# A DMA-bound gather-matmul kernel: the output laid out and stored in groups of eight batches instead of four, in a ring of 24 batches

## Chip, core and metric

The kernel runs on one core of one Trainium2 chip. The metric is the device time of one execution in microseconds (us), the median of the runs; lower is better. Engines are called as the profile calls them: PE (TensorE), PEld (its weight loads), DVE (VectorE), ACT (ScalarE), POOL (GpSimd) and SP (SyncE, which issues nearly all DMAs here). DMA is the work of the core's 16 DMA engines.

## What is computed

Two conditioned residual layers, one after the other, on x of 128 batches x 128 channels x 1024 positions in float32 (64 MiB):

```python
def reference(x, itok_B_1_198, itok_B_0_7, fside_8xS_0, L0_cond_weights, L1_cond_weights):
    # w0: 200 tables of 128 x 128, w1: 8 tables of 128 x 128, bias: 8 x 128
    x = x + einsum('bct,bcd->bdt', x, w0[itok_B_1_198])
    x = x + einsum('bct,bcd->bdt', x, w1[itok_B_0_7]) + bias[itok_B_0_7][:, :, None]
    return x
```

Each batch picks its own w0 and w1. Since (I + w1)(I + w0) = (I + w1) w0 + (I + w1), the kernel forms one 128 x 128 matrix M per batch, out = M x + bias, and streams x through it once.

## The kernel before, in words

**Layout.** The host lays x out as 32 *quads* of four batches, [32, 128, 4, 1024], so that one partition's share of a quad is one row of 16 KB in HBM; out has the same layout. On the chip, `xy` is a ring of 8 *pairs* of batches (RING = 8, line 30), 16 batches or four quads; a result overwrites its x in place, and the ring is stored and loaded again quad by quad, in 8 rounds.

**Weights.** `w0_home` has a place for the w0 table of every batch. A table is loaded for a batch only if no earlier batch had the same condition word (`load_w0`, lines 138 to 145, a conditional DMA per batch); the first 16 batches are loaded without that test (`load_w0_first`). Each table is 128 rows of 512 B, 64 KB. POOL copies a pair's two tables and its two (I + w1) tables with bias into `w0_pick` and `j_pick` (`pick`, lines 231 to 246), which have one slot per pair of the ring.

**Compute, per pair s.** PE forms the two products (I + w1) w0 in PSUM (`product`, line 291), DVE adds I + w1 into `m_sb` (line 374), PE multiplies M with x, a batch as two halves of 512 columns (`results`, line 310), DVE adds the bias to the left half and writes it to `xy` (line 382), ACT does the same with the right half (line 406). The product of the next pair stands between the two batches of a pair.

**Order of the transfers.** SP's stream is written out by hand and sets the order on the one queue that carries the data. It starts with the w1 block, two pair loads, and then, per quad, four w0 tables and the next quad of x (lines 176 to 184). Quads 0 and 1 of the first round are stored by pairs (lines 188 to 194), all others as quads. The loop (lines 203 to 209) repeats one step per quad:

```python
load_w0_of(*after)                                # four conditional table loads
store_quad(r + (q - AHEAD) // QUADS, (q - AHEAD) % QUADS)   # waits for its results
load_quad_again(*now)                             # waits until the store before has landed
```

So a load is issued when the quad that was in its place has been stored, and by then one further store is already in the queue. The last quad is loaded as a pair and four halves of 256 KB, and stored so (lines 211 to 225, and ACT's lines 417 to 421). POOL's pick of a pair waits until the quad that held its slot has been stored (line 276) and its tables have landed (line 234).

Of the kernel before, what the change touches and what calls it, by code (L numbers as in the profile page):

```python
# [7 lines left out]
ALU = mybir.AluOpType  # L8
# [3 lines left out]
def conditioned_residual_kernel(nc, x, cond, w0_t, w1_bias, out):  # L12
# [11 lines left out]
    NQ, C, QB, T = x.shape  # L24
    B = NQ * QB
# [4 lines left out]
    RING = 8  # L30
    QUAD = QB // PAIR
    QUADS = RING // QUAD
# [7 lines left out]
    AHEAD = QUADS - 1  # L40
    BY_PAIR = 2
    assert QUADS == 4 and QUAD == 2 and PAIRS % RING == 0 and HALF <= 512 and RING % MB == 0 and ROUND_B % YB == 0

    with ExitStack() as ctx:
# [10 lines left out]
        w0_pick = sb("w0_pick", [C, RING, PAIR, D])  # L55

        j_all = sb("j_all", [C, N1, D + 1])
        j_pick = sb("j_pick", [C, RING, PAIR, D + 1])
        m_sb = sb("m_sb", [C, RING, PAIR, D])
# [28 lines left out]
        stored = [sem(f"stored{q}") for q in range(QUADS)]  # L88
# [15 lines left out]
        def slots(q):  # L104
            return xy[:, q * QUAD:(q + 1) * QUAD, :, :].rearrange("c s k t -> c (s k t)")

# [6 lines left out]
        def stored_once(r, q):  # L113

            return r * 16 + (16 if q < BY_PAIR else 0)

# [3 lines left out]
        def _(sp):  # L120
# [26 lines left out]
            def load_quad(r, q):  # L147
                sp.dma_start(slots(q), quad_of(x, r, q)).then_inc(x_loaded[q], 16)  # L148

            def load_pair(n, s, loaded):  # L150
                sp.dma_start(xy[:, s, :, :].rearrange("c k t -> c (k t)"), pair_of(x, n, s)).then_inc(loaded, 16)  # L151
# [7 lines left out]
            def store_quad(r, q):  # L159

                wait_out(r, q * QUAD + QUAD - 1)
                sp.dma_start(quad_of(out, r, q), slots(q)).then_inc(stored[q], 16)  # L162

            def store_pair(r, s):
                wait_out(r, s)
                sp.dma_start(pair_of(out, r * QUADS + s // QUAD, s), xy[:, s, :, :].rearrange("c k t -> c (k t)"))\
                  .then_inc(stored[s // QUAD], 16)

            def load_quad_again(r, q):
                sp.wait_ge(stored[q], stored_once(r, q))  # L170
                load_quad(r, q)
# [9 lines left out]
            for q in range(QUADS):  # L181
                load_w0_first(q)
                if q < QUADS - 1:
                    load_quad(0, q + 1)
# [3 lines left out]
            load_w0(1, 0)  # L188
            store_pair(0, 0)
            load_w0(1, 1)  # L190
            store_pair(0, 1)
            load_w0(1, 2)
            store_pair(0, 2)
            store_pair(0, 3)
            load_quad_again(1, 0)
            load_w0(1, 3)
            store_quad(0, 2)
            load_quad_again(1, 1)
            load_w0_of(1, 2)
            store_quad(0, 3)  # L200
            load_quad_again(1, 2)
# [9 lines left out]
            store_quad(ROUNDS - 1, 0)  # L211
            sp.wait_ge(stored[QUADS - 1], stored_once(ROUNDS - 1, QUADS - 1))
            load_pair(NQ - 1, LAST - 1, x_loaded[QUADS - 1])
            for k in range(PAIR):
                for h in range(2):
                    sp.dma_start(xy[:, LAST, k, half(h)], x[NQ - 1, :, QB - PAIR + k, half(h)])\
                      .then_inc(last_x_loaded[2 * k + h], 16)
            for q in range(1, QUADS - 1):
                store_quad(ROUNDS - 1, q)
            store_pair(ROUNDS - 1, LAST - 1)  # L220
            for k in range(PAIR):

                b = LAST * PAIR + k
                sp.wait_ge(left_out[b % YB], (ROUNDS - 1) * (ROUND_B // YB) + b // YB + 1)
                sp.dma_start(out[NQ - 1, :, QB - PAIR + k, half(0)], xy[:, LAST, k, half(0)]).then_inc(last_stored, 16)
# [4 lines left out]
        def _(pool):  # L230
            def pick(r, s):


                pool.wait_ge(w0_loaded[s], r * (PAIR * 16) + PAIR * 16)
                _, words = nc.values_load_multi_w_load_instructions(
                    pick_words[0:1, bass.ds(r * ROUND_B + s * PAIR, PAIR), :].rearrange("o b f -> o (b f)"),
                    engines=(mybir.EngineType.Pool,),
                    skip_runtime_bounds_check_because="each word is checked against its own range below")
                for k in range(PAIR):
                    home = nc.s_assert_within(words[2 * k], 0, B - 1)  # L240
                    i = nc.s_assert_within(words[2 * k + 1], 0, N1 - 1)
                    nc.gpsimd.tensor_copy(w0_pick[:, s, k, :],  # L242
                                          w0_home[:, bass.ds(home, 1), :].rearrange("k b c -> k (b c)"))
                    last = nc.gpsimd.tensor_copy(  # L244
                        j_pick[:, s, k, :], j_all[:, bass.ds(i, 1), :].rearrange("c n d -> c (n d)"))
                last.then_inc(picked, 1)

            def pick_first(s):


                _, words = nc.values_load_multi_w_load_instructions(
                    cond_words[0:1, 1, s * PAIR:(s + 1) * PAIR], engines=(mybir.EngineType.Pool,),
                    skip_runtime_bounds_check_because="each word is checked against its own range below")
                for k in range(PAIR):
                    i = nc.s_assert_within(words[k], 0, N1 - 1)
                    last = nc.gpsimd.tensor_copy(  # L256
                        j_pick[:, s, k, :], j_all[:, bass.ds(i, 1), :].rearrange("c n d -> c (n d)"))
                last.then_inc(picked, 1)
# [14 lines left out]
            with pool.Fori(1, ROUNDS) as r:  # L273
                for s in range(RING):

                    pool.wait_ge(stored[s // QUAD], stored_once(r, s // QUAD))
                    pick(r, s)

        @block.tensor
        def _(pe):  # L280
            def product(r, s, first=False):
# [7 lines left out]
                for k in range(PAIR):  # L289
                    w0_of_k = w0_home[:, s * PAIR + k, :] if first else w0_pick[:, s, k, :]  # L290
                    last = nc.tensor.matmul(m_ps[:, s % MB, k * D:(k + 1) * D], w0_of_k,  # L291
                                            j_pick[:, s, k, 0:D], start=True, stop=True)
                last.then_inc(product_ready, 1)

            def results(r, s, k, first=False, last=False):

                b = s * PAIR + k
                if k == 0:
                    if first and s < QUAD:
                        pe.wait_ge(pair_loaded[s], 16)  # L300
                    elif not last:
                        pe.wait_ge(x_loaded[s // QUAD], r * 16 + (16 if s >= QUAD else 0))
                    pe.wait_ge(m_ready[s % MB], r * (RING // MB) + (s // MB + 1))
                for h in range(2):
                    if last:
                        pe.wait_ge(last_x_loaded[2 * k + h], 16)
# [3 lines left out]
                    nc.tensor.matmul(y_ps[:, b % YB, h, :], m_sb[:, s, k, :], xy[:, s, k, half(h)],  # L310
# [19 lines left out]
            with pe.Fori(1, ROUNDS) as r:  # L330
# [3 lines left out]
                for s in range(1, RING):  # L334
                    results(r, s - 1, 0)
                    product(r, s)
                    results(r, s - 1, 1)
            for k in range(PAIR):
                results(ROUNDS - 1, LAST, k, last=True)

        @block.vector
        def _(dve):
# [27 lines left out]
            def sum_m(r, s):  # L370
# [3 lines left out]
                nc.vector.tensor_tensor(m_sb[:, s, :, :],  # L374
                                        m_ps[:, s % MB, 0:PAIR * D].rearrange("c (k d) -> c k d", k=PAIR),
                                        j_pick[:, s, :, 0:D], ALU.add).then_inc(m_ready[s % MB], 1)

            def left(r, s, k):
# [3 lines left out]
                nc.vector.tensor_scalar(xy[:, s, k, half(0)], y_ps[:, b % YB, 0, :], j_pick[:, s, k, D:D + 1], None,  # L382
# [4 lines left out]
            with dve.Fori(0, ROUNDS - 1) as r:  # L387
# [4 lines left out]
            for s in range(RING):  # L392
                left(ROUNDS - 1, s, 0)
                if s < LAST:
                    sum_m(ROUNDS - 1, s + 1)
                left(ROUNDS - 1, s, 1)

        @block.scalar
        def _(act):
            def right(r, s, k):  # L400

                b = s * PAIR + k
                if k == 0:
# [3 lines left out]
                                     bias=j_pick[:, s, k, D:D + 1]).then_inc(right_out[b % YB], 1)  # L407

            act.dma_start(cond_words[:].rearrange("o f b -> o (f b)"), cond).then_inc(cond_loaded, 16)
            with act.Fori(0, ROUNDS - 1) as r:  # L410
# [3 lines left out]
            for s in range(RING - 1):  # L414
                for k in range(PAIR):
                    right(ROUNDS - 1, s, k)
            for k in range(PAIR):
                b = LAST * PAIR + k
                right(ROUNDS - 1, LAST, k)
                act.wait_ge(right_out[b % YB], (ROUNDS - 1) * (ROUND_B // YB) + b // YB + 1)  # L420
                act.dma_start(out[NQ - 1, :, QB - PAIR + k, half(1)], xy[:, LAST, k, half(1)]).then_inc(last_stored, 16)
            for q in range(QUADS):

                act.wait_ge(stored[q], stored_once(ROUNDS, q))
# [25 lines left out]
```

## Time and profile before

| | us |
|---|---|
| median of 3 runs | 343.14 (342.82 to 343.14) |
| the profiled execution's own time | 343.0 |
| its span, first to last instruction | 341.2 |
| PE busy | 272.9 (80%) |
| DVE busy | 126.3 (37%) |
| ACT busy | 97.0 (28%) |
| POOL busy | 65.8 (19%) |

The profile takes one execution apart. Busy times are those of an engine's instructions; a DMA share is the mean busy share of the 16 DMA engines. In the slices, each of 40 equal parts of the span has a digit of tenths (9 is 90% or more). In the chain of waits, the last instruction is followed back to what released it, and so on to the start. "SPq" is SP's own queue of instructions, DMA issues among them. L148 is line 148 of the kernel.

### The profile page before, as it was taken

How to read it: one execution, taken by the hardware profiler on the slowest of the kernel's cores; microseconds unless marked ns; L12 is line 12 of the kernel's file. 1: busy time of each engine (PE TensorE's matmuls, PEld its weight loads, DVE VectorE, ACT ScalarE, POOL GpSimd, SP SyncE). 2: the span in 40 equal slices, each digit the busy share in tenths (PEclk: the TensorE clock that was granted, in tenths of full speed). 3: DMA queues.
4: the chain of work that ended last, by engine and by line, in shares of the span. 5: the costliest groups of instructions: out<-in, count | busy, mean ns of one | idle time of the engine just before them, and what ended most of it. 6: DMA issues, size and time to landing. Idle time of an engine off the chain costs nothing.

```text
span 341.2 us, 4867 instructions
## 1 busy us (share of the span) xinstructions
PE 272.9 (80%) x774; PEld 131.8 (39%) x774; DVE 126.3 (37%) x202; ACT 97.0 (28%) x135; POOL 65.8 (19%) x249
## 2 busy tenths in 40 slices
PE   1799997678777798786997977889697987978980
PEld 1355443334333354343443433444343443434430
DVE  3145543343333334243442433434243432424440
ACT  1033352232322224132241324313143321323330
POOL 2400311131122211222111222121222111222000
PEclk9999999999999979799897999979799997989996
DMA  7999999999999999999999999999999999999993
GB/s 304 417 409 396 422 430 419 413 423 421 432 434 423 426 422 414 431 424 423 427 427 423 431 430 426 427 421 426 433 426 430 427 429 426 425 426 424 413 387 137
DMA packets 24058, 140.80 MB, mean 413 GB/s; under 512 B 2673, under 2 KB 14322, under 8 KB 15474
## 3 DMA queue, kind: packets, MB, share of 16 engines
q1 hardware_dynamic: 23760, 140.20, 98.7%
q10 hardware_dynamic: 290, 0.53, 0.4%
q14 instruction: 7, 0.06, 0.0%
q8 instruction: 1, 0.02, 0.0%
HBM read 76.03 MB, written 67.11 MB: 419 GB/s over the span
## 4 chain that ended last, share of the span: by engine, by line
DMA 61%; SPq 16%; PE 13%; issue 7%; ACT 0%; DVE 0%; DVEq 0%
DMA out<-xy 54%; PE y_ps L310 11%; SPq L129 9%; SPq L123 5%; DMA xy<-x 4%; DMA w_home<-w_t 2%; PE m_ps L291 2%; SPq L148 2%; ACT xy L406 0%; SPq L162 0%; SPq L151 0%; SPq L203 0%; SPq L156 0%; PE home_ps L324 0%; SPq L176 0%
## 5 line engine op out<-in xcount | busy, mean ns | idle before, releaser
L310 PE MATMUL y_ps<-xy,m_sb 128*128 128x512 f32 x512 | 251.4, 627 | 49.2 <-DMA xy<-x 48.2
L310 PEld LDWEIGHTS y_ps<-xy,m_sb 128*128 128x128 f32 x512 | 94.6, 200 | 155.1 <-issue 155.1
L406 ACT ACTIVATE xy<-y_ps,j_pick 128x512 f32<-128x512 f32 x128 | 88.0, 687 | 227.4 <-PE y_ps L310 227.4
L382 DVE TENSOR_SCALAR xy<-y_ps,j_pick 128x512 f32<-128x512 f32 x128 | 96.1, 751 | 147.9 <-PE y_ps L310 147.9
L242 POOL COPY w_pick<-w_home 128x128 f32 x112 | 33.2, 296 | 238.3 <-issue 238.3
L291 PEld LDWEIGHTS m_ps<-j_pick,w_pick 128*128 128x128 f32 x224 | 35.7, 200 | 30.2 <-issue 29.7
L374 DVE TENSOR_TENSOR m_sb<-m_ps,j_pick 128x256 f32<-128x256 f32 x64 | 27.2, 425 | 47.7 <-PE m_ps L291 46.1
L291 PE MATMUL m_ps<-j_pick,w_pick 128*128 128x128 f32 x224 | 34.9, 279 | 0.0
L244 POOL COPY j_pick<-j_all 128x129 f32 x112 | 33.4, 298 | 0.1
L291 PE MATMUL m_ps<-j_pick,w_home 128*128 128x128 f32 x32 | 5.9, 315 | 6.6 <-DMA w_home<-w_t 6.6
L406 ACT ACT_TABLE_LOAD x7 | 9.0, 1283 | 7.5 <-POOL j_pick L256 7.4
L291 PEld LDWEIGHTS m_ps<-j_pick,w_home 128*128 128x128 f32 x32 | 5.7, 225 | 10.6 <-POOL j_pick L256 7.2
L256 POOL COPY j_pick<-j_all 128x129 f32 x16 | 4.8, 298 | 9.9 <-issue 9.5
L316 PE MATMUL cond_ps<-cond_row,ones 1*128 1x128 f32 x2 | 0.8, 482 | 2.4 <-DVE cond_row L345 2.4
L365 DVE TENSOR_TENSOR load_words<-home_ps,batch_less_b 1x128 int32<-1x128 f32 x1 | 0.3, 280 | 5.0 <-PE home_ps L324 5.0
L348 DVE TENSOR_TENSOR j_all<-j_all,eye 128x1024 f32<-128x1024 f32 x1 | 1.2, 1226 | 1.9 <-DMA j_all<-w_bias 1.9
L316 PEld LDWEIGHTS cond_ps<-cond_row,ones 1*128 1x128 f32 x2 | 0.5, 305 | 2.4 <-issue 2.4
L345 DVE CAST cond_row<-cond_words 1x128 f32<-1x128 int32 x1 | 0.2, 215 | 2.1 <-DMA cond_words<-cond 2.1
L324 PE MATMUL home_ps<-eye,home_less_b 128*1 128x128 f32 x2 | 0.6, 394 | 0.0
L317 PEld LDWEIGHTS cond_ps<-ones,cond_row 1*128 1x128 f32 x2 | 0.5, 328 | 0.0
L317 PE MATMUL cond_ps<-ones,cond_row 1*128 1x1 f32 x2 | 0.4, 277 | 0.0
L355 DVE TENSOR_SCALAR same<-cond_ps,cond_col 128x128 f32<-128x128 f32 x1 | 0.4, 351 | 0.0
(16 smaller groups left out, 2.8 us busy)
## 6 DMA issues: line engine op xcount, KB each, us to landing
xy<-x SPq DMA_DIRECT2D x30, 2048.0 KB, 15.1
out<-xy SPq DMA_DIRECT2D x29, 2048.0 KB, 15.0
w_home<-w_t SPq DMA_DIRECT2D x128, 64.0 KB
out<-xy SPq DMA_DIRECT2D x5, 1024.0 KB, 9.7
xy<-x SPq DMA_DIRECT2D x3, 1024.0 KB, 7.7
xy<-x SPq DMA_DIRECT2D x4, 256.0 KB, 13.4
j_all<-w_bias SPq DMA_DIRECT2D x1, 516.0 KB, 3.4
out<-xy SPq DMA_DIRECT2D x2, 256.0 KB, 4.7
```

Of the source, the lines that this page charges most:

```text
L123: return nc.values_load_multi_w_load_instructions(words, engines=(mybir.EngineType.SP,), min_val=0, max_val=N0 - 1, skip_runtime_bounds_ch ...
L129: sp.dma_start(w0_home[:, bass.ds(b, 1), :].rearrange("k b c -> k (b c)"), w0_t[bass.ds(i, 1), :, :].rearrange("n k c -> (n k) c"), cond=n ...
L148: sp.dma_start(slots(q), quad_of(x, r, q)).then_inc(x_loaded[q], 16)
L242: nc.gpsimd.tensor_copy(w0_pick[:, s, k, :], w0_home[:, bass.ds(home, 1), :].rearrange("k b c -> k (b c)"))
L244: last = nc.gpsimd.tensor_copy(j_pick[:, s, k, :], j_all[:, bass.ds(i, 1), :].rearrange("c n d -> c (n d)"))
L256: last = nc.gpsimd.tensor_copy(j_pick[:, s, k, :], j_all[:, bass.ds(i, 1), :].rearrange("c n d -> c (n d)"))
L291: last = nc.tensor.matmul(m_ps[:, s % MB, k * D:(k + 1) * D], w0_of_k, j_pick[:, s, k, 0:D], start=True, stop=True)
L310: nc.tensor.matmul(y_ps[:, b % YB, h, :], m_sb[:, s, k, :], xy[:, s, k, half(h)], start=True, stop=True).then_inc(y_ready, 1)
L316: nc.tensor.matmul(cond0_ps[:, 0:B], ones[:], cond0_row[:], start=True, stop=True)
L374: nc.vector.tensor_tensor(m_sb[:, s, :, :], m_ps[:, s % MB, 0:PAIR * D].rearrange("c (k d) -> c k d", k=PAIR), j_pick[:, s, :, 0:D], ALU.a ...
L382: nc.vector.tensor_scalar(xy[:, s, k, half(0)], y_ps[:, b % YB, 0, :], j_pick[:, s, k, D:D + 1], None, ALU.add).then_inc(left_out[b % YB], 1)
L406: nc.scalar.activation(xy[:, s, k, half(1)], y_ps[:, b % YB, 1, :], ACT.Identity, bias=j_pick[:, s, k, D:D + 1]).then_inc(right_out[b % YB ...
```

## The change

`out` is laid out as 16 groups of eight batches, [16, 128, 8, 1024], so that one partition's share of a group is a row of 32 KB. x keeps its layout, and loads stay in quads. The ring `xy` grows from 8 to 12 pairs (24 batches, three *eights*, six quads); there are 5 full rounds and a tail of four pairs. Stores: batches 1 to 24 by pairs, batches 25 to 32 by two halves of a group, then eleven groups whole, and the last group as a half, a pair and four halves of a batch. In the loop, a step issues the tables of a quad, the store of the eight before, the tables of the next quad, waits until the eight in its place has been stored, and loads two quads. `w0_pick`, `j_pick` and `m_sb` get PB = 4 slots instead of 8, and POOL's pick waits until the results of the pair four earlier are out (`wait_free`) instead of for a store. The first 24 batches' tables, not the first 16, are loaded without the test.

The diff, cut to its core:

```diff
-    RING = 8
     QUAD = QB // PAIR
+    EIGHT = EB // PAIR
+    EIGHTS = 3
+    RING = EIGHTS * EIGHT
...
+    PB = 4
+    TAIL = PAIRS - ROUNDS * RING
+    END = TAIL - 1
...
-        w0_pick = sb("w0_pick", [C, RING, PAIR, D])
+        w0_pick = sb("w0_pick", [C, PB, PAIR, D])
...
-        def stored_once(r, q):
-            return r * 16 + (16 if q < BY_PAIR else 0)
+        def stored_once(r, e):
+            return EIGHT * 16 + r * 16 + (16 if e == 0 else 0)
...
+            def store_eight(r, e):
+                wait_out(r, e * EIGHT + EIGHT - 1)
+                sp.dma_start(eight_of(out, r, e), slots(e * EIGHT, EIGHT)).then_inc(stored[e], 16)
+
+            def store_part(r, s, pairs):
+                wait_out(r, s + pairs - 1)
+                e = s // EIGHT
+                sp.dma_start(part_of(out, r * EIGHTS + e, s % EIGHT, pairs), slots(s, pairs)).then_inc(stored[e], 16)
+
+            def step(r, e):
+                load_w0_of(r, 2 * e)
+                store_eight(*((r - 1, e + 1) if e + 1 < EIGHTS else (r, 0)))
+                load_w0_of(r, 2 * e + 1)
+                sp.wait_ge(stored[e], stored_once(r - 1, e))
+                load_quad(r, 2 * e)
+                load_quad(r, 2 * e + 1)
...
             sp.wait_ge(home_ready, 4)
...
+            load_w0_of(1, 0)
+            for s in range(EIGHT + QUAD):
+                store_part(0, s, 1)
+            sp.wait_ge(stored[0], EIGHT * 16)
+            load_quad(1, 0)
+            load_w0_of(1, 1)
+            for s in range(EIGHT + QUAD, 2 * EIGHT):
+                store_part(0, s, 1)
+            load_quad(1, 1)
+            load_w0_of(1, 2)
+            for s in range(2 * EIGHT, 2 * EIGHT + QUAD):
+                store_part(0, s, 1)
+            sp.wait_ge(stored[1], EIGHT * 16)
+            load_quad(1, 2)
             load_w0_of(1, 3)
-            with sp.Fori(1, ROUNDS - 1) as r:
-                for q in range(QUADS - 1, 2 * QUADS - 1):
-                    now = (r + q // QUADS, q % QUADS)
-                    after = (r + (q + 1) // QUADS, (q + 1) % QUADS)
-                    load_w0_of(*after)
-                    store_quad(r + (q - AHEAD) // QUADS, (q - AHEAD) % QUADS)
-                    load_quad_again(*now)
+            for s in range(2 * EIGHT + QUAD, RING):
+                store_part(0, s, 1)
+            load_quad(1, 3)
+            load_w0_of(1, 4)
+            store_part(1, 0, QUAD)
+            sp.wait_ge(stored[2], EIGHT * 16)
+            load_quad(1, 4)
+            load_w0_of(1, 5)
+            store_part(1, QUAD, QUAD)
+            load_quad(1, 5)
+            with sp.Fori(2, ROUNDS) as r:
+                for e in range(EIGHTS):
+                    step(r, e)
+
+            load_w0_of(ROUNDS, 0)
+            store_eight(ROUNDS - 1, 1)
+            load_w0_of(ROUNDS, 1)
+            sp.wait_ge(stored[0], stored_once(ROUNDS - 1, 0))
+            load_quad(ROUNDS, 0)
+            load_pair(NQ - 1, END - 1, last_pair_loaded)
...
+            store_eight(ROUNDS - 1, 2)
+            store_part(ROUNDS, 0, QUAD)
+            store_part(ROUNDS, END - 1, 1)
...
+            def wait_free(r, s):
+                n, behind = (r, s - PB) if s >= PB else (r - 1, s - PB + RING)
+                for k in range(PAIR):
+                    b = behind * PAIR + k
+                    pool.wait_ge(left_out[b % YB], n * (ROUND_B // YB) + (b // YB + 1))
+                    pool.wait_ge(right_out[b % YB], n * (ROUND_B // YB) + (b // YB + 1))
...
-                    pool.wait_ge(stored[s // QUAD], stored_once(r, s // QUAD))
                     pick(r, s)
...
-    QB = 4
+    EB, QB = 8, 4
...
-    out = nc.dram_tensor("out", x_quads.shape, mybir.dt.from_np(x.dtype), kind="ExternalOutput").ap()
+    out = nc.dram_tensor("out", (B // EB, C, EB, T), mybir.dt.from_np(x.dtype), kind="ExternalOutput").ap()
```

The other lines follow from these: PE, DVE and ACT index the shallower buffers with s % PB, their loops run over 12 pairs, and their last part covers the four pairs of the tail.

## Rows read from the trace of the kernel before

**Rows 1.** The page's 40 slices of the span (DMA in tenths).
```profile
DMA  7999999999999999999999999999999999999993
GB/s 304 417 409 396 422 430 419 413 423 421 432 434 423 426 422 414 431 424 423 427 427 423 431 430 426 427 421 426 433 426 430 427 429 426 425 426 424 413 387 137
```
**Rows 2.** DMA packets and queues (packets, MB, share of 16 engines), HBM traffic.
```profile
DMA packets 24058, 140.80 MB, mean 413 GB/s; under 512 B 2673, under 2 KB 14322, under 8 KB 15474
q1 hardware_dynamic: 23760, 140.20, 98.7%
q14 instruction: 7, 0.06, 0.0%
HBM read 76.03 MB, written 67.11 MB: 419 GB/s over the span
```
**Rows 3.** The chain that ended last, shares of the span by engine.
```profile
DMA 61%; SPq 16%; PE 13%; issue 7%; ACT 0%; DVE 0%; DVEq 0%
```
**Rows 4.** Windows: PE, PEld, DVE, ACT, POOL busy, clock, DMA share, GB/s.
```profile
20.00:40.00 20.00, 20.00 (x63) 10.03 (x62) 9.86 (x16) 7.07 (x11) 2.14 (x8) 1.00 1.04 412
60.00:300.00 240.00, 197.13 (x557) 94.18 (x556) 89.45 (x140) 70.35 (x98) 50.04 (x187) 0.95 1.01 426
324.00:325.00 1.00, 1.00 (x4) 0.45 (x3) 0.29 (x1) 0.09 (x1) 0.00 (x0) 1.00 0.22 90
333.00:335.00 2.00, 0.00 (x0) 0.00 (x0) 0.00 (x0) 0.00 (x0) 0.00 (x0) 1.00 1.03 386
336.00:341.20 5.20, 0.00 (x0) 0.00 (x0) 0.00 (x0) 0.00 (x0) 0.00 (x0) 0.50 0.06 25
```
**Rows 5.** DMA issues by line (KB each, median us from issue to landing).
```profile
xy<-x SPq DMA_DIRECT2D x30, 2048.0 KB, 15.1
out<-xy SPq DMA_DIRECT2D x29, 2048.0 KB, 15.0
out<-xy SPq DMA_DIRECT2D x5, 1024.0 KB, 9.7
...
out<-xy SPq DMA_DIRECT2D x2, 256.0 KB, 4.7
```
**Rows 6.** The chain in order of time, start phase (start us, us, what).
```profile
12.73 3.75 PE y_ps L310 x4
...
21.63 3.44 PE y_ps L310 x8
...
25.51 3.44 PE y_ps L310 x8
```
**Rows 7.** SP's queue: its longest wait (total, times, longest); the chain at a loop branch.
```profile
SPq L148 <- DMA out<-xy: 101.5, 25, 5.0
...
218.54 0.22 issue
```
**Rows 8.** PE's timeline from 304 us, ACT's group, granted clock at 305 us.
```profile
304.83 3.62 PE L310 MATMUL y_ps<-xy,m_sb 128*128 128x512 f32 x4 [2.43 <-DMA xy<-x]
312.61 1.88 PE L310 MATMUL y_ps<-xy,m_sb 128*128 128x512 f32 x4
315.36 1.96 PE L310 MATMUL y_ps<-xy,m_sb 128*128 128x512 f32 x4 [0.88 <-DMA xy<-x]
321.48 1.88 PE L310 MATMUL y_ps<-xy,m_sb 128*128 128x512 f32 x4
...
L406 ACT ACTIVATE xy<-y_ps,j_pick 128x512 f32<-128x512 f32 x128 | 88.0, 687 | 227.4 <-PE y_ps L310 227.4
...
305.00:306.00 1.00, 1.00 (x2) 0.48 (x3) 0.00 (x0) 0.00 (x0) 0.00 (x0) 0.50 0.99 426
```
**Rows 9.** POOL: timeline of two pairs' picks, its costliest register line.
```profile
199.10 0.30 POOL L242 COPY w_pick<-w_home 128x128 f32 x1 [6.70 <-issue]
201.56 0.30 POOL L242 COPY w_pick<-w_home 128x128 f32 x1 [1.21 <-issue]
...
L240 POOLq FUSED_REGOPS  x112: 152/152/157, 34.8 to 313.8; - x112
```

More of the change, by code:

```diff
@@ L24, in conditioned_residual_kernel @@
     NQ, C, QB, T = x.shape
+    NE, _, EB, _ = out.shape
     B = NQ * QB
@@ L87, in conditioned_residual_kernel @@
         w0_loaded = [sem(f"w0_loaded{s}") for s in range(RING)]
-        stored = [sem(f"stored{q}") for q in range(QUADS)]
+        stored = [sem(f"stored{e}") for e in range(EIGHTS)]
+        last_pair_loaded = sem("last_pair_loaded")
         last_x_loaded = [sem(f"last_x_loaded{n}") for n in range(2 * PAIR)]
@@ L111, in pair_of, with eight_of, part_of, last_out @@
             return t[n, :, (s % QUAD) * PAIR:(s % QUAD + 1) * PAIR, :].rearrange("c k t -> c (k t)")
-        def stored_once(r, q):
-            return r * 16 + (16 if q < BY_PAIR else 0)
+        def eight_of(t, r, e):
+            return t[bass.ds(r * EIGHTS + e, 1), :, :, :].rearrange("n c k t -> (n c) (k t)")
+        def part_of(t, n, s, pairs):
+            return t[n, :, s * PAIR:(s + pairs) * PAIR, :].rearrange("c k t -> c (k t)")
+        def stored_once(r, e):
+            return EIGHT * 16 + r * 16 + (16 if e == 0 else 0)
+        def last_out(k, h):
+            return out[NE - 1, :, EB - PAIR + k, half(h)]
         block = ctx.enter_context(nc.Block())
@@ L217, in _ @@
                       .then_inc(last_x_loaded[2 * k + h], 16)
[L218 to L220 removed]
+            store_eight(ROUNDS - 1, 2)
+            store_part(ROUNDS, 0, QUAD)
+            store_part(ROUNDS, END - 1, 1)
             for k in range(PAIR):
[L223 to L225 removed]
+                b = END * PAIR + k
+                sp.wait_ge(left_out[b % YB], ROUNDS * (ROUND_B // YB) + b // YB + 1)
+                sp.dma_start(last_out(k, 0), xy[:, END, k, half(0)]).then_inc(last_stored, 16)
@@ L274, in _ @@
                 for s in range(RING):
-                    pool.wait_ge(stored[s // QUAD], stored_once(r, s // QUAD))
                     pick(r, s)
+            for s in range(TAIL):
+                pick(ROUNDS, s)
         @block.tensor
@@ L298, in results @@
                 if k == 0:
-                    if first and s < QUAD:
+                    if last and s >= QUAD:
+                        if s < END:
+                            pe.wait_ge(last_pair_loaded, 16)
+                    elif first and s < QUAD:
                         pe.wait_ge(pair_loaded[s], 16)
-                    elif not last:
+                    else:
                         pe.wait_ge(x_loaded[s // QUAD], r * 16 + (16 if s >= QUAD else 0))
@@ L304, in results @@
                 for h in range(2):
-                    if last:
+                    if last and s == END:
                         pe.wait_ge(last_x_loaded[2 * k + h], 16)
@@ L337, in _ @@
                     results(r, s - 1, 1)
+            results(ROUNDS - 1, LAST, 0)
+            product(ROUNDS, 0)
+            results(ROUNDS - 1, LAST, 1)
+            for s in range(1, TAIL):
+                results(ROUNDS, s - 1, 0, last=True)
+                product(ROUNDS, s)
+                results(ROUNDS, s - 1, 1, last=True)
             for k in range(PAIR):
-                results(ROUNDS - 1, LAST, k, last=True)
+                results(ROUNDS, END, k, last=True)
         @block.vector
@@ L391, in _ @@
                     left(r, s, 1)
[L392 to L396, printed above, removed]
+            for s in range(TAIL):
+                left(ROUNDS, s, 0)
+                if s < END:
+                    sum_m(ROUNDS, s + 1)
+                left(ROUNDS, s, 1)
         @block.scalar
@@ L413, in _ @@
                         right(r, s, k)
-            for s in range(RING - 1):
+            for s in range(END):
                 for k in range(PAIR):
-                    right(ROUNDS - 1, s, k)
+                    right(ROUNDS, s, k)
             for k in range(PAIR):
[L418 to L424, printed above, removed]
+                b = END * PAIR + k
+                right(ROUNDS, END, k)
+                act.wait_ge(right_out[b % YB], ROUNDS * (ROUND_B // YB) + b // YB + 1)
+                act.dma_start(last_out(k, 1), xy[:, END, k, half(1)]).then_inc(last_stored, 16)
+            for e in range(EIGHTS):
+                act.wait_ge(stored[e], stored_once(ROUNDS - 1, e) + (32 if e == 0 else 0))
 def kernel(x, itok_B_1_198, itok_B_0_7, fside_8xS_0, L0_cond_weights, L1_cond_weights):
```

74 lines of the change are left out of this document (25 added, 49 removed).

## The prediction, made before the changed kernel ran

> **What bounds the kernel now.** I read the slices first. From the second slice to the last but one the DMA engines stand at 9 tenths or more, at 387 to 434 GB/s [rows 1]. The queue table shows who fills them: one hardware queue takes 98.7% of the sixteen engines' span, and 143.14 MB cross HBM [rows 2]. The chain of waits says the same: 61% of the span is DMA, PE 13% [rows 3]. Then the windows, stage by stage: in the loop, 60 to 300 us, the DMA share is 1.01 at 426 GB/s (a share can pass 1 because neighbouring packets overlap slightly in the records) and PE is busy 197 of 240 us [rows 4]. So nothing that only shortens a wait can pay there; only bytes, packets, or time in which a DMA engine has no work.
>
> The same view shows the end: from 336 us to the close the DMA share is 0.06 at 25 GB/s [rows 4]. One sixteenth is 0.0625: a single DMA engine, at its usual rate (426/16 = 27 GB/s), works some 5 us after the fifteen others are done. I infer that each engine carries a fixed share of every transfer, so that the kernel ends when this one has moved its share. The second at 324 us with share 0.22 [rows 4] is a pause of the others: twelve or so are idle, it need not be.
>
> **The base.** The profiled execution took 343.0 us for a span of 341.2, so 1.8 us lie around the span; the median of the runs is 343.14, 0.14 above it. Runs spread over 0.3 us; about 0.2% (0.7 us) is what a measurement of this kernel can tell from no change.
>
> **The change, part by part.**
>
> *Fewer, longer rows.* Before, stores write 29 x 128 rows of 16 KB, 5 x 128 of 8 KB and 4 x 128 of 2 KB (two halves from SP, two from ACT) [rows 5], 4,864 rows. After, batches 1 to 24 go by pairs (12 stores, rows of 8 KB), the next eight by two stores of 16 KB rows, eleven groups of eight in rows of 32 KB, the last group as a quad, a pair and four halves: 13 x 128 + 3 x 128 + 11 x 128 + 4 x 128 = 3,968 rows. That is 896 fewer, 56 per engine. Loads keep their 30 quads, 3 pairs and 4 halves. Packets of 8 KB and more number 24058 - 15474 = 8584 [rows 2], and loads and stores before have 7552 + 1024 = 8576 rows of 8 or 16 KB: one packet per row, so far. What does a packet cost beyond its bytes? The 2 KB rows run last, at 333 to 335 us: 386 GB/s, or 16 x 2048 / 386 = 85 ns per packet; 16 KB rows at the loop's 426 take 615 ns [rows 4]. A line through both has 9 ns per packet; that is an upper end, as engines begin to run out of work there. Gain: 56 x 9 ns = 0.5 us at most. If a 32 KB row is moved as two packets, the eleven stores gain nothing and the extra pair stores show: 5,376 packets, 32 more per engine, a loss of 0.3 us. As every row so far is one packet I take a gain of 0.3 and keep -0.5 to +0.3.
>
> *One more table load.* The first ring's weights are loaded without the need test: 24 batches instead of 16. The page has 14322 - 2673 = 11649 packets between 512 B and 2 KB [rows 2], or 91 loads of 128 rows. Among batches 17 to 24 the inputs repeat one condition (56, batches 16 and 21), so 92: 64 KB, 4 KB per engine at 27 GB/s plus 8 packets of up to 9 ns, +0.2 us.
>
> *Fewer turns between loads and stores.* Per eight batches four transfers alternate; after, one store stands against two loads in a row. The loop's 426 against the best slice's 434 GB/s [rows 1, 4] is 240 x 8/434 = 4.4 us in all. Some 75 table loads in or near the loop, each 8 packets of 9 ns per engine longer than its bytes, make 5.4, so nothing need be left for turns: 0, with -2.2 (half of 4.4) kept as a rival.
>
> *The start.* PE goes on producing a pair every 3.9 us from 12.7 us [rows 6], while the queue now has 24 batches of loads, 12.6 MB, with 1.6 MB of tables and the 0.5 MB block: at 412 GB/s [rows 4] to about 38 us. By then five or six pairs are stored into the queue, 13 us more, to 50. The first reload waits for four of them, at about 48, with two pair stores still behind it. No engine runs dry: 0.
>
> *The loop's waits.* SP waits 101.5 us for stores to land [rows 7]: that is back-pressure of a full queue. Before, three transfers of 2 MB are outstanding (15 us from issue to landing [rows 5]). After, when a load waits for a 4 MB store, behind that store stand two quad loads and, if issued, the next store. A store of eight is issued when its last pair is out. From the landing of its last quad load at t, the queue still holds the previous store and two loads, 8.4 MB, 19.7 us. PE needs 8.0 us per quad (315.4 to 323.4), and 9.7 (304.8 to 314.5) where it comes out of 2.4 us of idle and the granted clock is 0.50, the 1.2 GHz level [rows 8]; the first quad landed 4.9 us earlier: 9.7 + 8.0 - 4.9 + 0.7 for ACT's last activation [rows 8] = t + 13.5. Cover left: 6.2 us, so 0. Behind the waiting store on SP are four table loads and the next two quad loads; those are 20 us from being needed.
>
> *POOL's new waits.* A pick now waits until the pair four earlier is out, where before it waited for a store. A pair of picks takes 2.5 us with its word load [rows 9], and PE needs them some 2.5 pairs, 9.7 us, after that release: hidden by 7 us. If it were not, PE would stall, and PE has 43 of 240 us free. DVE and ACT work unchanged. Shallower weight buffers cost nothing by the same cover.
>
> *The end.* The last load is followed by the 4 MB store, then 2 MB, 1 MB and halves, 8.4 MB of queue against 11 us of PE work; the pause at 324 us goes. If the last engine shared it, -0.8 us; I take 0.
>
> Sum against the profiled execution: 343.0 - 0.3 + 0.2 = 342.9, and with the 0.14 to the median **343.0 us**: no change. Its own ends: -0.5 - 0.8 below, +0.3 + 0.2 above, so 341.9 to 343.6.
>
> **Rivals.**
>
> *A, the loops are fetched anew (slower).* Bodies grow from 8 to 12 pairs; POOL executes 155 instructions per round now, counted over its lines, of which one stands in [rows 9], and about 300 with four more waits per pair. Instruction fetches are DMA packets too: 7 on their queue, 0.06 MB, 8.6 KB each [rows 2], 0.32 us at 27 GB/s. If every one of four rounds fetched four such packets on the engine that ends last, 16 x 0.32 = +5.1: 348.1. It decides from the point where a body no longer stays on the engine. Against: at the loop's branches now SP idles 0.22 us, no fetch [rows 7]; on any other DMA engine the 5 us it ends earlier swallow it. The Trainium skill (Runtime: NRT & Kernel Launch, Instruction fetch mechanics) says most engines hold two blocks of 256 instructions, and that a branch back out of them waits for a fetch; by that POOL's body still fits unless it straddles three blocks. Chance 0.10.
>
> *B, writes spread worse (slower).* The sixteen engines' rows lie twice as far apart in HBM. The trace has stores at one pitch only, so the price is bounded by the slowest store stretch, 386 against 426 GB/s [rows 4]: 46.1 MB in 32 KB rows would take 108 us x (426/386 - 1) = +11 us, 354. With no row between, I take a third, 347. Against: rows of 2 to 16 KB differ by no more than their packets. The Trainium skill (DMA: Bandwidth & Descriptors, Latency and other measured facts) has power-of-two pitches slow down, 207 GB/s at 512 KiB against 214 full, 103 at 4 MiB; it gives none at 16 or 32 KB, and no run here shows one. By its first step an estimate would be +3.7. Chance 0.06.
>
> *C, a store is issued late (slower).* If PE took over 19.7 us from the last landing, each microsecond more is lost in up to twelve groups: 3 us, +36, 379. It takes both quads and more at the 1.2 GHz level; the rows show it for one batch after an idle (3.62 against 1.96 us) [rows 8]. Chance 0.04.
>
> *D, turns cost (faster).* Half of the 4.4 us: 340.8. For it: slices differ. Against: table packets account for it. Chance 0.18.
>
> That the 32 KB rows are cut in two is inside the forecast (343.5).
>
> **How the numbers follow.** Forecast 0.62, A 0.10, B 0.06, C 0.04, D 0.18. The range 340.8 to 345.0 holds the forecast's ends, D, and the lighter forms of A and B; outside lie C and most of A and B. D gives faster 0.18, the forecast with its ends within 0.2% gives same 0.60 and 0.02 faster; A, B and C slower 0.20.
>
> **What would show it.** Packets of 8 KB and more fall by some 900 if 32 KB is one packet. The loop's rate stays 423 to 430 GB/s with share 1.0 (D: over 430; B: below 415). A single engine still closes the span, share 0.06 for about 5 us; a longer tail speaks for A, with more packets on the instruction queue. A share under 0.9 anywhere between 10 and 330 us speaks for C and would make the forecast wrong.

## The result, and the profile after

The changed kernel takes 348.12 us (347.38 to 348.44) against 342.98 (342.68 to 343.14) for the kernel before on the same chip: ratio 1.0152, 95% interval 1.0133 to 1.0172, so **5 us slower**, outside the predicted range of 340.8 to 345.0. The profiled execution took 348.36 us, its span is 346.6; before, 343.0 and 341.2.

The page of the changed kernel: the slices that answer to [rows 1], then the packets and queues of [rows 2] and the chain of [rows 3].

```profile
DMA  7999999999999999999999999999999989999976
GB/s 304 419 401 407 401 420 415 432 426 419 421 421 438 418 423 433 410 433 419 437 435 384 432 400 447 375 424 439 404 441 407 396 368 391 422 395 406 448 316 238
DMA packets 23199, 140.92 MB, mean 407 GB/s; under 512 B 2577, under 2 KB 14354, under 8 KB 15506
...
q1 hardware_dynamic: 22896, 140.26, 98.3%
...
q8 instruction: 3, 0.05, 0.1%
q14 instruction: 10, 0.08, 0.1%
HBM read 76.03 MB, written 67.11 MB: 413 GB/s over the span
...
DMA 49%; PE 34%; SPq 9%; issue 4%; ACT 1%; DVE 0%; DVEq 0%
```

The bytes are the same. From the twenty-second slice on, slices of 368 to 400 GB/s appear where before nearly all stood above 420; and a third of the chain is now PE, where it was 13%.

Windows of the changed kernel (columns as in [rows 4]):

```profile
140.00:180.00 40.00, 32.23 (x86) 15.73 (x85) 13.72 (x22) 9.62 (x14) 8.03 (x30) 0.87 1.01 423
220.00:260.00 40.00, 32.82 (x93) 15.83 (x92) 14.66 (x23) 12.12 (x17) 8.57 (x32) 0.92 1.01 416
260.00:300.00 40.00, 33.50 (x96) 16.58 (x95) 15.41 (x24) 11.00 (x16) 8.57 (x32) 0.93 0.95 387
277.00:278.00 1.00, 0.00 (x0) 0.00 (x0) 0.00 (x0) 0.53 (x1) 0.00 (x0) 1.00 0.09 37
299.00:300.00 1.00, 0.94 (x1) 0.50 (x2) 0.00 (x0) 0.00 (x0) 0.00 (x0) 0.50 0.32 82
330.00:332.00 2.00, 2.00 (x6) 0.92 (x5) 0.75 (x1) 0.69 (x1) 0.00 (x0) 1.00 0.08 33
344.00:346.60 2.60, 0.00 (x0) 0.00 (x0) 0.00 (x0) 0.00 (x0) 0.00 (x0) 0.50 0.06 24
```

Until 180 us the rate is that of before. Then the DMA engines run out of work for moments: their share is 0.09 in one microsecond at 277 us, 0.32 in one at 299 and 0.08 in two at 330.

SP's longest waits in the changed kernel, which answer to [rows 7], and from its timeline the store and the two loads after the pause at 277 us:

```profile
SPq L171 <- DVE xy L432: 83.8, 14, 12.2
SPq L163 <- DMA out<-xy: 25.4, 3, 10.6
...
277.77 0.35 SPq L177 DMA_DIRECT2D out<-xy  x1
282.23 2.36 SPq L163 DMA_DIRECT2D xy<-x  x2
```

Before, SP waited 101.5 us for stores to land, behind a full queue; now it waits 84 us for DVE's outputs, that is, for compute. PE's timeline in the changed kernel tells what compute waits for (as in [rows 8]; in brackets the idle time ahead):

```profile
299.06 3.75 PE L353 MATMUL y_ps<-xy,m_sb 128*128 128x512 f32 x4 [4.70 <-DMA xy<-x]
...
321.44 3.24 PE L353 MATMUL y_ps<-xy,m_sb 128*128 128x512 f32 x4 [3.71 <-DMA xy<-x]
```

The DMA issues of the changed kernel, as in [rows 5]; a load takes 19.3 us to land, where before it took 15.1:

```profile
xy<-x SPq DMA_DIRECT2D x30, 2048.0 KB, 19.3
out<-xy SPq DMA_DIRECT2D x11, 4096.0 KB, 18.0
```

The line at 321.44 is the last full quad. Before, its counterpart starts at 315.36 [rows 8]. From that start to the end it is 25.8 us before (341.2 - 315.36) and 25.2 after (346.6 - 321.44). So the whole loss lies ahead of it: **the last full load is delivered 6 us later**. That holds for most kernels below (not for those with earlier loads or a cut load), and it is the line to look for in each.

### The profile page after: what moved, and what is told of

The parts are those of the page before. It is cut to its first block, busy times and chain, and to the rows that moved or that the text cites. A ratio compares the mean times of both kernels' runs of the same rounds, so it can differ in the third digit from the quotient of the medians.

```text
span 346.6 us, 4773 instructions
## 1 busy us (share of the span) xinstructions
PE 278.5 (80%) x774; PEld 136.9 (40%) x774; DVE 126.3 (36%) x202; ACT 94.4 (27%) x133; POOL 64.0 (18%) x241
## 2 busy tenths in 40 slices
DMA packets 23199, 140.92 MB, mean 407 GB/s; under 512 B 2577, under 2 KB 14354, under 8 KB 15506
## 4 chain that ended last, share of the span: by engine, by line
DMA 49%; PE 34%; SPq 9%; issue 4%; ACT 1%; DVE 0%; DVEq 0%
DMA xy<-x 35%; PE y_ps L353 30%; DMA out<-xy 12%; SPq L144 5%; PE m_ps L331 4%; SPq L138 2%; DMA w_home<-w_t 2%; ACT xy L456 1%; SPq L177 1%; SPq L163 0%; SPq L182 0%; SPq L166 0%; DVE xy L432 0%; PE home_ps L367 0%; SPq L196 0%
## 5 line engine op out<-in xcount | busy, mean ns | idle before, releaser
L353 PE MATMUL y_ps<-xy,m_sb 128*128 128x512 f32 x512 | 255.6, 640 | 50.4 <-DMA xy<-x 49.4
L353 PEld LDWEIGHTS y_ps<-xy,m_sb 128*128 128x128 f32 x512 | 98.1, 205 | 154.7 <-issue 150.2
L280 POOL COPY w_pick<-w_home 128x128 f32 x104 | 30.8, 296 | 216.0 <-DVE xy L432 89.5
L331 PE MATMUL m_ps<-j_pick,w_pick 128*128 128x128 f32 x208 | 34.2, 291 | 0.0
L331 PE MATMUL m_ps<-j_pick,w_home 128*128 128x128 f32 x48 | 8.3, 301 | 7.1 <-DMA w_home<-w_t 7.1
L331 PEld LDWEIGHTS m_ps<-j_pick,w_home 128*128 128x128 f32 x48 | 8.1, 214 | 13.0 <-issue 13.0
## 6 DMA issues: line engine op xcount, KB each, us to landing
xy<-x SPq DMA_DIRECT2D x30, 2048.0 KB, 19.3
```

What stands on the lines that cost most here:

```text
L280: nc.gpsimd.tensor_copy(w0_pick[:, s % PB, k, :], w0_home[:, bass.ds(home, 1), :].rearrange("k b c -> k (b c)"))
L353: nc.tensor.matmul(y_ps[:, b % YB, h, :], m_sb[:, s % PB, k, :], xy[:, s, k, half(h)], start=True, stop=True).then_inc(y_ready, 1)
```

## The experiments

All are read against the kernel before on the same chip. The theories at the start, with their letters in the expectations: the loops' code (rival A, there F), the 32 KB rows (P), the layout in HBM (B), the late 4 MB store (rival C, there Q).

**The code.** All five loops written out, in both kernels; one of the lines:

```diff
-            with sp.Fori(2, ROUNDS) as r:
+            for r in range(2, ROUNDS):
```

> The kernel before with its five loops (SP, POOL, PE, DVE, ACT) written out, nothing else changed. Theory F (the engine that ends last carries instruction fetches, and longer loop bodies are fetched anew each round): all code is now fetched once, so that engine gets more packets; the single-engine tail of 5 us grows to 8 us or more, and the time goes to 346 to 350 us. Theory Q (a store of eight is issued so late that DMA engines run dry): nothing of that is here, 343 us. Theory P (packets of 32 KB cost more than two of 16 KB): 343 us.

> The changed kernel with its five loops written out. F: if the loop bodies of 12 pairs were fetched anew each round already, writing them out adds little, 347 to 350 us; if they stayed on the engines, it rises as the kernel before does when written out. Q: 348 us, the waits are the same. P: 348 us.

Measured: before 343.41 us, ratio 1.0022 (1.0012 to 1.0031); after 347.38, 1.0140 (1.0124 to 1.0157). In both the page counts 25 instruction packets (19 and 6), where the kernels with loops have 8 and 13. Fetching all the code costs the kernel before 0.7 us and the changed one nothing: A falls as the main cause.

**The rows and the store's moment.** The 4 MB store as two of 2 MB, at the same point, then each as soon as its four batches are out:

```diff
+                for h in range(2):
+                    wait_out(r, e * EIGHT + h * QUAD + QUAD - 1)
+                    sp.dma_start(half_eight_of(out, r, e, h), slots(e * EIGHT + h * QUAD, QUAD)).then_inc(stored[e], 16)
```

> The changed kernel, each store of eight batches issued as two transfers of 2 MB in rows of 16 KB, one right behind the other, at the same point after the same wait. P: back to 343 to 344 us. F and Q: 347.5 to 349 us, with the same pauses of the DMA engines near 277, 287 and 331 us.

> As the one with two stores, but the first half of an eight is issued as soon as its own four batches are out, some 8 us earlier. Q: the queue keeps work, no pause after 270 us, 343 to 344.5 us. F: the engine that ends last is as late as before, 346 to 348.5 us, while the other engines lose their pauses. P: 343 to 344 us.

Measured: at the same point (without the wait inside the loop) 347.93 us, 1.0166 (1.0128 to 1.0204); as soon as ready 347.33, 1.0140 (1.0123 to 1.0157). With rows of 16 KB again the loss stays: P falls. Windows of the version that stores each half as soon as it is ready:

```profile
220.00:260.00 40.00, 32.14 (x95) 15.87 (x95) 14.66 (x23) 12.28 (x17) 8.49 (x32) 0.93 1.02 428
260.00:300.00 40.00, 34.57 (x98) 17.23 (x97) 15.43 (x25) 10.99 (x16) 8.50 (x32) 0.93 1.01 423
325.00:330.00 5.00, 5.00 (x16) 2.37 (x16) 2.68 (x4) 1.62 (x3) 0.00 (x0) 1.00 0.16 66
```

The loop never runs dry any more (428 and 423 GB/s after 416 and 387), and the kernel is only 0.8 us faster: the pause has moved to 325 us. The late store is a symptom.

**The layout.** The two-store version with `out` in quads, the ready-halves version likewise, the changed kernel with rows 36 KB apart instead of 32, and the kernel before with `out` in eights:

```diff
-    out = nc.dram_tensor("out", (B // EB, C, EB, T), mybir.dt.from_np(x.dtype), kind="ExternalOutput").ap()
+    out = nc.dram_tensor("out", (B // EB, C, EB + 1, T), mybir.dt.from_np(x.dtype), kind="ExternalOutput").ap()
```

> The changed kernel with its ring, order and waits, each store of eight issued as two transfers at the same point as before, but out laid out in quads as in the kernel before (rows 16 KB apart in HBM instead of 32 KB). Theory B (the wider spacing of the rows in HBM slows the writes of the engine that ends last): 343 to 344.5 us, against 347.9 with two stores in the layout by eights. Theory Q (with stores of eight at one point the other engines run dry and the last loads come late): 347 to 348.5 us, unchanged.

> The ring of 24 with half-eights stored as soon as they are ready (347.3 us in the layout by eights), out laid out in quads as before: the late store and the wide spacing are both taken away, the ring, the shallow weight buffers and the start by pairs stay. B: 342.5 to 343.5 us. Q: 347, as with the halves in the other layout. If it stays at 347, neither is the cause and the ring is.

> The changed kernel with out padded to nine batches per row in HBM, so that rows of 32 KB lie 36 KB apart; transfers and order as in the change. B, if the spacing of 32 KB as a power of two does it: 343 to 345 us. B, if any wider spacing does it, and Q: 347 to 349 us.

> The kernel before with ring, order, waits and transfers unchanged, but out laid out by eights: each quad is stored as rows of 16 KB that lie 32 KB apart. B: 346 to 348.5 us, with a single engine ending 8 us or more after the others. Q: 342.5 to 343.3 us, nothing that it speaks of is changed.

Measured: 349.29 us (1.0208, 1.0191 to 1.0225); 347.53 (1.0156, 1.0135 to 1.0177); 347.86 (1.0178, 1.0144 to 1.0212); and 342.53, 0.9997 (0.9972 to 1.0022). Writes at a pitch of 32 KB cost the kernel before nothing, and quads don't cure the changed one: B falls. What is left is the ring of 24 and what comes with it: the four slots, the longer loops and the order that the ring allows.

**The slots, the ring, the cover.** First the kernel before with four slots for tables and sums and GpSimd's new waits; then a ring of 24 with the order of before, quad by quad; then the same with loads two quads earlier. The last two differ in one number:

```diff
-    AHEAD = 3
+    AHEAD = 5
...
             def step(r, q):
                 load_w0_of(*at(r, q + 1))
                 store_quad(*at(r, q - AHEAD))
                 sp.wait_ge(stored[q], stored_once(r, q))
                 load_quad(r, q)
```

> The kernel before with one other part of the change: w0_pick, j_pick and m_sb have four slots instead of eight, and GpSimd waits for the outputs of the pair four back instead of for the store of the quad. Ring of 16 batches, SP's order and out as before. If the four slots and GpSimd's waits are the cause: about 347.5 us, ratio 1.012 to 1.018. If the ring of 24 is the cause, or the loads that are issued in twos: 343 us, ratio 0.998 to 1.003.

> A ring of 24 batches and four slots, but SP's order of the kernel before: by quads, the table loads of the next quad, the store of the quad three back, the wait for the store of the slot, the load of one quad; out in quads, the first two quads stored by pairs. If the loads in twos (and the stores in fours that come with them) are the cause: 343 us, ratio 0.997 to 1.004. If the ring of 24 itself is (its addresses, its longer rounds): 347.5 us, ratio 1.012 to 1.018.

> As the run with the ring of 24 and quads, but the store before each load is that of the quad five back, so that a load is issued two quads earlier against the compute: the ring's eight more batches are cover for the loads and not for the stores. If what costs in the changed kernel is a cover that is used up when one DMA engine falls behind: 341 to 343.5 us, ratio 0.994 to 1.002, and SP's waits for DVE all but go. If the ring itself slows that engine: 346 to 348 us, ratio 1.010 to 1.016, even with the loads early.

Measured: four slots 343.72 us, 1.0025 (1.0015 to 1.0035); ring of 24 by quads 347.32, 1.0132 (1.0115 to 1.0150); with loads earlier 344.04, 1.0034 (1.0022 to 1.0046). So neither the 4 MB stores nor the loads in twos are needed for the loss: the kernel before's own order does it on a ring of 24. With loads two quads earlier three quarters of it are back. It is tempting to read this as cover (time by which loads run ahead of the compute), but the run changes a second thing. With five quads ahead on a ring of six, a load waits again for the store just ahead of the newest one, as in the kernel before. SP's longest wait in that run:

```profile
SPq L156 <- DMA out<-xy: 113.4, 25, 6.3
```

The wait alone, without earlier loads, gives as much back (1.0037, the run with the wait below). So no run shows that earlier loads gain anything by themselves.

The trace also marks sixteen landings per whole transfer, one for each DMA engine's share. The sixteenth landing minus the eighth tells how far the last engine lags behind the middle one. Here is this lag for these runs and those above, as the median over the transfers of 1 MB and more that landed within 11 us of the time named, in us:

```
                        at 100  at 180  at 315   span   span - lag at 315
before                    3.2     3.7     5.5   341.2   335.7
before, eight layout      2.6     3.4     5.1   340.7   335.6
before, written out       2.5     4.1     5.8   342.0   336.2
before, four slots        3.1     4.0     6.3   342.2   335.9
ring 24, loads early      2.4     4.7     6.7   342.3   335.6
ring 24 by quads          2.7     5.1     8.3   344.6   336.3
halves, quad layout       2.7     6.1     9.2   345.1   335.9
halves when ready         2.9     6.3     9.1   345.3   336.2
after                     2.8     6.0     4.7   346.6   341.9
two stores, quad layout   2.9     6.3     5.4   345.9   340.5
```

In the first eight, whose loop never runs dry, the span is 336 us plus this lag, within 0.4 us. Before, one engine is 3.2 us behind at 100 us and 5.5 at 315; with the ring of 24 it falls back faster. In the seven of the eight that don't load earlier, the last full load reaches its eighth landing at 309.7 to 310.9 us whatever the span. Its last landing moves from 314.8 to 320.0 us, and the end follows 25.3 to 26.2 us behind that. In the last two rows the lag stops at 6 us, as the fifteen others run dry and wait: there the loss shows as pauses. In the changed kernel it falls from 6.3 us on the load that lands at 283 us to 4.1 on the one at 299, across the pauses from 277 to 289 us. Three more that run dry in the loop (the changed kernel written out, with two stores, and with rows 36 KB apart) are like these two: the difference in the last column is 339.5 to 341.3.

**Taking work off that engine.** If the engine is the one that serves the last eight of 128 rows, a load cut into rows 0 to 119 and 120 to 127 relieves it (for the one load that is cut):

```diff
-                sp.dma_start(slots(q), quad_of(x, r, q)).then_inc(x_loaded[q], 16)
+                sp.dma_start(to[0:120, :], of[0:120, :]).then_inc(x_loaded[q], 16)
+                sp.dma_start(to[120:128, :], of[120:128, :]).then_inc(rest, 16)
```

> The kernel before; one load of four batches (the tenth to twelfth quad's place: quad 2 of the second round, some 85 us in) is issued as two transfers, rows 0 to 119 and rows 120 to 127, GpSimd and the rest as before. If one DMA engine that works on alone at the end (the share of 0.06 behind 336 us) sets the time, and the last eight rows of a 128-row transfer are its share, it gets 128 KB less to move, some 4.9 us by the steady rate: 338.5 to 340 us, ratio 0.987 to 0.993, and the low share at the end of the windows goes. If the late engine is another one, or the end is set by the compute behind the last loads: 342.5 to 344 us, ratio 0.999 to 1.004. The Trainium skill (DMA Engines, How many engines) says that a transfer of 120 rows runs on the fifteen lowest engines and one of 8 rows on the eight lowest.

> The changed kernel with the same split of one load, that of the last quad of the second round (some 115 us in). If what costs is that one engine delivers later and later, and so the loads and the compute behind them come late: the engine has 4.9 us less to move, and the time falls by 3 to 5 us, to 343.5 to 345.5 us, ratio 1.002 to 1.008; SP's waits for DVE fall from 84 us. If the cause is the ring's order of loads and stores whatever that engine does: 347.5 to 349 us, ratio 1.013 to 1.018.

> As the run before it, with a second load split, that of the last full quad (some 300 us in), which the end of the compute waits for. If that engine's lateness sets the end: 341 to 343.5 us, ratio 0.995 to 1.002, no slower than the kernel before. If only the order does: as the changed kernel, 347.5 to 349 us.

> The ring of 24 batches with loads five quads ahead of the stores (344.0 us), with two loads split in the same way, quad 2 of the second round and the last full quad. That run ended with one engine at work for some 7 us (96 GB/s in the last slice). If that engine's work alone is the tail: 336.5 to 339 us, ratio 0.982 to 0.989, faster than both kernels. If the tail belongs to the last stores and not to one engine: 343.5 to 345 us.

Measured: 348.43 us, 1.0159 (1.0144 to 1.0174); 352.50, 1.0275 (1.0261 to 1.0288); 359.94, 1.0490 (1.0465 to 1.0515); 354.40, 1.0342 (1.0322 to 1.0362). All are far off both theories: each cut load costs 4 to 6 us. A window of the first of the four, and below it its DMA issues, show where:

```profile
59.00:69.00 10.00, 4.10 (x13) 1.78 (x11) 2.08 (x4) 2.06 (x3) 1.13 (x4) 0.85 1.00 206
```

Its DMA issues, the whole loads and the one of 120 rows:

```profile
xy<-x SPq DMA_DIRECT2D x29, 2048.0 KB, 15.0
...
xy<-x SPq DMA_DIRECT2D x1, 1920.0 KB, 21.9
```

For some 10 us the engines are busy all the time at half the bytes, 206 GB/s: a transfer of 120 rows runs at half the rate (the median 16 KB packet of this stretch took 1.25 us, where 0.61 is usual), and lands 7 us later. By the landing marks fifteen engines took it and eight the rest; that agrees with the Trainium skill (DMA: Bandwidth & Descriptors, "Why a DMA increments its semaphore by 16 and not by 1", which is the page that the expectation names by another name). The load landed at 72 us, not at some 85. One engine is then 5 us ahead of the middle one up to 114 us and 2 us at 125; from 178 us on it is 1 us ahead or less. Meanwhile another still lags, by 1.8 us at 100 us and 4.5 at 315. So the engine that the cut relieves is not the late one, and this cut could not take the lateness away.

**The wait.** On the ring of 24, slots come free earlier, so SP issues a load right behind a store. The kernel before cannot: its ring makes it wait until the store ahead has landed. Given back to the ring of 24 by one line:

```diff
                 sp.wait_ge(stored[q], stored_once(r, q))
+                before, slot = at(r, q - AHEAD - 1)
+                sp.wait_ge(stored[slot], stored_once(before + 1, slot))
                 load_quad(r, q)
```

> The ring of 24 batches by quads (347.3 us) with one wait more: SP issues a load only when the store of the quad four back has landed, as the kernel before does because its ring leaves it no choice. Ring, slots, order and layout stay. If the loads that are issued without that wait are the cause: 343.5 to 344.5 us, ratio 1.002 to 1.005, as with four slots alone. If the ring is (its addresses, its longer rounds): 346.5 to 348 us, ratio 1.010 to 1.016.

> A ring of 20 batches by quads, loads four quads ahead of the stores, ten slots for the tables and sums (no four-slot waits). If the four slots and the longer ring were what the version with early loads lost (344.0 us against 342.9), and the earlier loads gain at the end: 341.5 to 343 us, ratio 0.996 to 1.001. If the ring beyond 16 batches costs by itself: 343.5 to 345 us, ratio 1.002 to 1.006.

Measured: with the wait 343.95 us, 1.0037 (1.0017 to 1.0056); without it the ratio was 1.0132. **One more wait makes the ring of 24 faster**, by 0.95% or 3.3 us. Both have 13 instruction packets, so fetches don't explain the difference. A ring of 20 with loads one quad earlier and ten slots takes 344.88, 1.0063 (1.0039 to 1.0087). It has the wait too:

```profile
SPq L156 <- DMA out<-xy: 120.0, 26, 6.1
```

So what this ring loses is not the missing wait. A longer ring costs something beside it here, and what that is no run isolates. No version beat the kernel before by more than the noise. SP's longest waits on the ring of 24 without that wait:

```profile
SPq L164 <- DVE xy L414: 108.8, 28, 7.9
```

PE's timeline of the same kernel, the last full quad:

```profile
319.34 1.98 PE L335 MATMUL y_ps<-xy,m_sb 128*128 128x512 f32 x4 [0.76 <-DMA xy<-x]
```

SP's longest waits with it:

```profile
SPq L185 <- DMA out<-xy: 101.2, 22, 8.0
SPq L164 <- DVE xy L417: 17.9, 7, 7.5
```

PE's timeline with it, the last full quad:

```profile
316.85 1.98 PE L338 MATMUL y_ps<-xy,m_sb 128*128 128x512 f32 x4 [0.68 <-DMA xy<-x]
```

SP's timeline of each, one step in the loop, first without the wait:

```profile
203.14 0.35 SPq L170 DMA_DIRECT2D out<-xy  x1
203.69 0.35 SPq L156 DMA_DIRECT2D xy<-x  x1
```

and with it:

```profile
204.01 0.35 SPq L170 DMA_DIRECT2D out<-xy  x1
208.94 0.35 SPq L156 DMA_DIRECT2D xy<-x  x1
```

Without the wait a load follows its store after 0.55 us, with it after 4.93. By the DMA issues it then takes 21.1 us to land without the wait and 15.1 with it, and the last full load comes 2.5 us later. From there to the end it is 25.3 and 25.5 us, as before. The lag at 315 us is 8.3 us without the wait, 6.7 with it (span 342.3, difference 335.6, in line with the table); the ring of 20 has 8.2 (344.1, 335.9; its profiled execution is 1 us above its median).

## Why the prediction was wrong, point by point

- **The bound**: right. The transfers of one DMA engine set the end, and the span follows its lag. But I read the 5 us of [rows 4] as a fixed share of every transfer that stays as it is. The landing marks show a lag that grows during the run, and faster or slower with the order and the waits of loads and stores.
- **Fewer, longer rows**: right. Packets of 8 KB and more fell from 8584 to 23199 - 15506 = 7693, by 891 of the 896 expected: a 32 KB row is one packet. Cutting the store in two gave no measurable loss (348.12 to 347.93).
- **One more table load**: right, 14354 - 2577 = 11777 packets, 92 loads.
- **Turns (D)**: no gain shows; 423 to 426 GB/s while the queue is full, as before.
- **The loop's waits**: this step failed. "Cover left: 6.2 us, so 0" takes a load to land on all engines at once. The pause at 277 us shows what happens instead. The group's second load lands on the eighth engine at 257.0 us and on the last one at 262.8, and PE waits for the last. What was queued behind it (a store and two loads, as the prediction counts) has landed on the eighth engine by 276.9 us. From the last landing that is 14.1 us of work, where the prediction has 19.7: the fifteen others have already moved the rest. The next store is issued at 277.77 us, 15.0 us after the landing, where the prediction has 13.5. So the cover was -0.9 us and not 6.2, and most of the difference is the lag. Where the DMA share falls to 0.32 at 299 us, PE has just waited 4.70 us for a load. I had also called SP's 101.5 us at the stores [rows 7] mere back-pressure, worth nothing. On the ring of 24 by quads that wait, given back, is worth 3.3 us.
- **POOL's new waits**: 0 was too low. Four slots with their waits cost 0.25%, 0.9 us, in the kernel before. The lag (6.3 where it was 5.5, one profile of each) points to the late engine again, and not to PE.
- **The end**: the pause at 324 us did not go; it became 0.08 for two microseconds at 330 us, and the tail behind the last full load kept its 25 us.
- **Rivals.** A gave the right time, 348.1, by luck: the runs refute its mechanism, fetches in every round, as the main one. Fetches still have a part. In the ring of 24 by quads the lag rises by 0.9 us at 120 us and by 0.6 at 158, just behind instruction packets at 114.7 and 155.5 us. The kernel before has no such packet between 64 and 319 us, and its lag shows no such step there. That suggests that the late engine carries these packets; what they cost in time no run isolates. B is refuted. C named the sign that came, a share under 0.9 inside the loop, at a chance of 0.04; it was seen as a PE that is too slow, and it is a load that is too late.

**What stays open**: why that engine loses more without the wait, and why it does on the ring of 20 with the wait in place. Of the 1.32% that the ring of 24 by quads loses, the wait accounts for 0.95, and four slots alone cost 0.25 (on the ring of 16). The changed kernel itself, which loses 1.52%, was not run with such a wait; that the same holds for it is argued from its trace and its likeness. That the lag sets the time rests on the fit over ten kernels (the first eight of the table, the ring of 24 with the wait and the ring of 20) and on the wait; taking the work off that engine failed.

## What to carry to other kernels

A transfer is there when its slowest engine has delivered. Work out cover from that landing, take off what the other engines have moved by then, and see in the trace whether the lag grows. A wait for a store to land, ahead of the next load, can be worth keeping though it looks like lost time; a deeper ring that takes it away is to be tried with that wait as well as without. A run that moves loads earlier may bring such a wait back unseen: look at what SP waits for before calling the gain cover. Where the end follows the last load's landing at a fixed distance, look for what delays that load and leave the rest.

## What the runs showed of the hardware that was not expected

- One DMA engine of sixteen falls behind the others: 3.2 us at 100 us and 5.5 us at 315 in the kernel before, up to 9.2 in others. Part of it comes in steps behind instruction packets, 0.9 and 0.6 us in the ring of 24 by quads at 120 and 158 us. The Trainium skill (DMA: Bandwidth & Descriptors, Latency and other measured facts) has two engines that are usually slower and suspects descriptor rings that only GpSimd's transfers use; here all transfers are issued from SP and ACT, and one still lags.
- A load of 120 rows of 16 KB ran at 206 GB/s with all engines busy, against 426 in the loop of the kernel before with 128 rows. Each such load cost 4 to 6 us.
- Writing all loops out, with 25 instruction packets where there were 8 and 13, cost 0.7 us in the kernel before and nothing in the changed one.
